# Cross attention with per-unit denominator sums on PE, key blocks inside the cross loop, and self-loop loads cut in pieces

### What is the reference?

```python
# self attention, 16 heads of 16
scores = einsum('bhid,bhjd->bhij', Q, K) / sqrt(16) + einsum('bhid,ijd->bhij', Q, rel_table[rel_idx])
x = layernorm(x + softmax(scores) @ V @ Wo + bo)
# cross attention, 16 heads of 64, 1024 context tokens
q = layer_norm(x) @ Wq;  k, v = split(layer_norm(context) @ Wkv);  k = apply_rope(k, cos, sin)
attn = softmax(clip(einsum('bhnd,bhsd->bhns', q, k) * 64 ** -0.5, -11.0, 11.0))
x = layernorm(x + einsum('bhns,bhsd->bhnd', attn, v).reshape(b, n, 1024) @ Wo + bo)
# mixture of experts: 8 experts, top 2, hidden 352, and a shared expert
x = layernorm(x + moe_forward(x))
```

### What was edited?

The denominators of the cross loop are formed in each unit: DVE adds the two token tiles of all four heads in one operation (`pairs`), and PE adds that over the partitions into one bank that stays open for a pass (`sums`). POOL adds nothing in the loop. ACT copies the output bank and the bank of the denominators to SBUF at the end of a pass (`take_sums`); DVE inverts and multiplies there. Value blocks 12 to 15 go between the loops, key blocks 12 to 15 into units 0, 2, 4 and 6 of the cross loop. In the self loop the loads of `stage_1`, `x_and_biases` and `w_o` leave POOL's queue for SyncE's, the first in four pieces, the second in two, behind the bias transfers of steps 1 to 7.

```diff
-    XS_BANKS, XO_BANKS, Y_BANK, QS_BANK = slice(0, 4), (4, 7), 5, 6
+    XO_BANK, Y_BANK, DEN_BANK, QD_BANK = 4, 5, 6, 7
...
-    UNITS = {0: 12, 1: 13, 2: 14, 3: 15}
-    Q_UNIT, SUM_UNIT, LAG = 2, 0, 1
+    UNITS = {0: 12, 2: 13, 4: 14, 6: 15}
+    HIGH_UNITS = {0: 10, 1: 11, 2: 12, 4: 13, 6: 14, 8: 15}
+    Q_UNIT, LAG = 2, 1
...
+    def keys_bank(i):
+        return Y_BANK if i in UNITS.values() else K_BANKS[i % 2]
...
+            if mm in (1, 2, 3, 4):
+                kv_, c = (1, 1, 0, 0)[mm - 1], (mm - 1) % 2
+                sp.wait_ge(clo_done, CT // 2)
+                sp.dma_start(stage_1[:, kv_, c], io["xWkv"][1, kv_, :, c]).then_inc(w_in[1][kv_], 16)
+            if mm == 5:
+                sp.dma_start(x_and_biases[:, 0:QT * D], io["x_and_biases"][:, 0:QT * D]).then_inc(xo_in, 16)
+            if mm == 6:
+                sp.dma_start(x_and_biases[:, QT * D:], io["x_and_biases"][:, QT * D:]).then_inc(xo_in, 16)
+            if mm == 7:
+                sp.wait_ge(rel_done, 1)
+                sp.dma_start(w_o[:], io["Wo"]).then_inc(wo_in, 16)
...
-        pool.dma_start(x_and_biases[:], io["x_and_biases"]).then_inc(xo_in, 16)
-        for kv_ in (1, 0):
-            pool.wait_ge(clo_done, CT // 2)
-            pool.dma_start(stage_1[:, kv_], io["xWkv"][1, kv_]).then_inc(w_in[1][kv_], 16)
-        pool.dma_start(w_o[:], io["Wo"]).then_inc(wo_in, 16)
...
-                for h in range(2):
-                    pool.tensor_tensor(acc_p[:, h], first[:, h], probs_2[:, b % PROBS, h], ALU.add).then_inc(accp_done, 1)
+        for i in range(min(UNITS.values()) - 2, PIECES):
+            keys(i)
+            low_key(i)
...
+        values(12)
+        values(13)
+        project_self(1)
+        values(14)
+        values(15)
         keys(10)
         keys(11)
-        project_self(1)
-        keys(12)
-        keys(13)
         turn_tokens()
-        keys(14)
         queries(0)
-        keys(15)
...
-                pe.wait_ge(rot_done, PIECES)
+                pe.wait_ge(rot_done, min(UNITS.values()))
             if p >= 2:
-                pe.wait_ge(rec_done, 2 * (p - 1))
+                pe.wait_ge(q2lo_done, p)
...
+            elif j == 0:
+                pe.wait_ge(o2_out, p)
...
-            for kk_ in range(2):
-                for h in range(XG):
-                    mm = pe.matmul(ps[h * XR:(h + 1) * XR, QS_BANK, 0:NQ], ones[:], sources[h // 2][:, h % 2, kk_ * NQ:(kk_ + 1) * NQ],
-                                   start=(first and kk_ == 0), stop=(last and kk_ == 1))
+            elif j == 0:
+                pe.wait_ge(den_out, p)
+            pe.wait_ge(add2_done, d + 1)
+            for h in range(XG):
+                mm = pe.matmul(ps[h * XR:(h + 1) * XR, DEN_BANK, 0:NQ], ones[:], pairs[:, d % 2, h], start=(j == 0), stop=(j == JS - 1))
+            mm.then_inc(sum_mm, 1)
...
-        PROJECTS = {2 * JS: 0, 3 * JS: 1}
+        PROJECTS = {2 * JS + 1: 0, 3 * JS: 1}
             if d >= LAG:
                 weigh(d - LAG)
+                sums(d - LAG)
             if d in UNITS:
-                values(UNITS[d])
-            if j == SUM_UNIT and 0 < p < XQ:
-                ...
-                sums(p - 1, (acc_p, acc_d))
+                keys(UNITS[d])
...
-        high_key(12)
         high_queries(0)
-        for i in range(13, PIECES):
-            high_key(i)
+        def take_sums(p):
+            act.wait_ge(sum_mm, (p + 1) * JS)
+            act.wait_ge(on_done, p)
+            act.copy(rec[:], ps[:, DEN_BANK, 0:NQ]).then_inc(den_out, 1)
+            if p >= 2:
+                act.wait_ge(proj_mm, p - 1)
+            act.copy(o_norm_2[:, p % 2].rearrange("p a n -> p (a n)"), ps[:, XO_BANK, :]).then_inc(o2_out, 1)
...
-                act.wait_ge((accp_done, accd_done)[a], (2 - a) * acc_count(b - PROBS))
+                act.wait_ge(add2_done, (b - PROBS) // 2 + 1)
             act.activation(probs_2[:, b % PROBS], ps[:, 2 * a:2 * a + 2, :], ACT.Exp, scale=XD ** -0.5).then_inc(exp2_done, 1)
+            if j == 0 and a and p:
+                take_sums(p - 1)
             if j == Q_UNIT and a and p + 1 < XQ:
                 high_queries(p + 1)
-            if a and d in UNITS:
-                values(UNITS[d])
+            if a and d in HIGH_UNITS:
+                high_key(HIGH_UNITS[d])
...
-            if a and j and d < ND - 1:
-                dve.tensor_tensor(acc_d[:], first[:], probs_2[:, b % PROBS], ALU.add).then_inc(accd_done, 1)
-            if p and a == 0 and j in (SUM_UNIT + 1, SUM_UNIT + 2):
+            if a:
+                dve.wait_ge(clip_done, b + 1)
+                if d >= 2:
+                    dve.wait_ge(sum_mm, d - 1)
+                both = probs_2[:, 2 * d % PROBS:2 * d % PROBS + 2].rearrange("p a h (k n) -> p (a h) k n", k=2)
+                dve.tensor_tensor(pairs[:, d % 2], both[:, :, 0], both[:, :, 1], ALU.add).then_inc(add2_done, 1)
+            if p and a == 0 and j in (1, 2):
                 invert(p - 1, j - 1)
...
+            if a and d - 1 in UNITS:
+                rotate(UNITS[d - 1])
```

More of the change, by code:

```diff
@@ L74 @@
 PROBS = 4
-ADDS = JS - 1
 NE, TOPK, HID = 8, 2, 352
@@ L240, in decoder_layer @@
         {"k_h1": ([P, 2 * QH, CS], F32R), "k_l1": ([P, 2 * QH, CS], F32R), "val_1": ([P, CT, HW], F32), "w_q": ([P, KC, INNER], F32), "q2": ([P, 2, 2, 2, NQ], F32R),
-         "probs_2": ([P, PROBS, 2, 2 * NQ], F32), "acc_d": ([P, 2, 2 * NQ], F32), "acc_p": ([P, 2, 2 * NQ], F32),
+         "probs_2": ([P, PROBS, 2, 2 * NQ], F32), "pairs": ([P, 2, XG, NQ], F32),
          "rec": ([P, NQ], F32), "o_norm_2": ([P, 2, 2, NQ], F32), "lat_t": ([P, KC, NQ], F32)},
@@ L244, in decoder_layer @@
     (kst, qst, r_sb, v, rel_x, bias, sc, probs_1, probs_t, o_1, w_o, k_h1, k_l1, val_1, w_q, q2,
-     probs_2, acc_d, acc_p, rec, o_norm_2, lat_t) = (places[n] for n in (
+     probs_2, pairs, rec, o_norm_2, lat_t) = (places[n] for n in (
          "kst", "qst", "r_sb", "v", "rel_x", "bias", "sc", "probs_1", "probs_t", "o_1",
-         "attn_wo", "k_h1", "k_l1", "val_1", "w_q", "q2", "probs_2", "acc_d", "acc_p", "rec", "o_norm_2", "lat_t"))
+         "attn_wo", "k_h1", "k_l1", "val_1", "w_q", "q2", "probs_2", "pairs", "rec", "o_norm_2", "lat_t"))
     early = w_o[:].rearrange("p g d -> p (g d)")
@@ L283, in decoder_layer @@
         "lat_mm latt_done x1b_done q2_mm q2hi_done q2lo_done s2_mm exp2_done clip_done pv2_mm")
-    accd_done, accp_done, den2_mm, rec_done, on_done, proj_mm, y2_mm = m.sems(
-        "accd_done accp_done den2_mm rec_done on_done proj_mm y2_mm")
+    add2_done, sum_mm, den_out, o2_out, rec_done, on_done, proj_mm, y2_mm = m.sems(
+        "add2_done sum_mm den_out o2_out rec_done on_done proj_mm y2_mm")
     xt_mm, xt_done, gate_mm, gexp_done, weight_done, wt_mm, wt_done, wb_mm, rt_done = m.sems(
@@ L360, in kk @@
         return half, g, quarter, part(k_hi), part(k_lo)
+    def keys_bank(i):
+        return Y_BANK if i in UNITS.values() else K_BANKS[i % 2]
     def queries_bank(p):
[L364 to L369, removed]
+        return QD_BANK if p else MISC
     def low_context(eng, i):
@@ L535, in _ @@
             low_key(i - 1)
-        pool.wait_ge(xo_in, 16)
+        pool.wait_ge(xo_in, 32)
         for t in range(QT):
             pool.tensor_tensor(x[:, t], x[:, t], b_o, ALU.add).then_inc(xb_done, 1)
-        pool.wait_ge(rel_done, 1)
-        pool.dma_start(w_o[:], io["Wo"]).then_inc(wo_in, 16)
         pool.memset(ones[:], 1.0).then_inc(consts, 1)
@@ L547, in _ @@
         split_keys_weights(1)
-        for i in range(CT, PIECES):
+        for i in range(CT, min(UNITS.values()) - 2):
             keys(i)
             low_key(i - 1)
-        low_key(PIECES - 1)
+        low_key(min(UNITS.values()) - 3)
         pool.wait_ge(norm_done, 2 * QT)
-        pool.wait_ge(xo_in, 16)
+        pool.wait_ge(xo_in, 32)
         for t in range(QT):
@@ L559, in _ @@
         loads += [(down[0:n, j], io["downT"][0:n, j], down_in) for j, n in enumerate(HCH)]
[L560 to L569, removed]
-                for h in range(2):
-                    pool.tensor_tensor(acc_p[:, h], first[:, h], probs_2[:, b % PROBS, h], ALU.add).then_inc(accp_done, 1)
[L572 to L579, removed]
+        for i in range(min(UNITS.values()) - 2, PIECES):
+            keys(i)
+            low_key(i)
+        pool.wait_ge(kk_mm, PIECES)
+        pool.wait_ge(vv_mm, PIECES)
+        for dst, src, sem in loads:
+            pool.dma_start(dst, src).then_inc(sem, 16)
+        pool.wait_ge(klo_done, PIECES)
         pool.wait_ge(pv2_mm, ND // 2)
@@ L647, in keys @@
             pe.wait_ge(clo_done, CT // 2 if half else quarter + 1)
-            if i >= 2:
+            if i in UNITS.values():
+                pe.wait_ge(vv_done, PIECES)
+                pe.wait_ge(rot_done, i)
+            elif i >= 2:
                 pe.wait_ge(rot_done, i - 1)
@@ L654, in keys @@
                     for n, (w, a) in enumerate(((w_hi, c_hi), (w_hi, c_lo), (w_lo, c_hi))):
```

(85 more changed lines are left out.)

### Where does the old version spend its time?

The page is one execution under the profiler, slowest core; times in us unless marked ns, Lnnn a source line. Parts: engine busy times, 40 slices in busy tenths (PEclk is TensorE's granted clock), DMA queues, the critical chain, the costliest instruction groups (busy, mean ns, idle before and its releaser), DMA issues.

```text
span 268.1 us, 6163 instructions; the slowest of 8 cores (263.5 to 268.1 us)
## 1 busy us (share of the span) xinstructions
PE 222.1 (83%) x2432; PEld 169.0 (63%) x2432; DVE 168.9 (63%) x301; ACT 124.1 (46%) x242; POOL 113.2 (42%) x124
## 2 busy tenths in 40 slices
PE   7847976959998799995296999979979978999980
PEld 7436755748886578784294677555646645766760
DVE  2457432656779866328944867788496388457565
ACT  1254645856898865511145543443234252023571
POOL 6232461521474703316389444556364058000460
PEclk9977798989999999999689999999979999999996
DMA  5999669885669730300000004052944300000001
GB/s 145 315 267 192 174 174 276 192 254 124 192 193 298 203 114 22 137 0 0 0 2 2 0 2 159 2 84 33 216 83 81 62 2 2 0 0 2 0 0 39
DMA packets 16331, 27.11 MB, mean 101 GB/s; under 512 B 1616, under 2 KB 12624, under 8 KB 16048
## 3 DMA queue, kind: packets, MB, share of 16 engines
q1 hardware_dynamic: 13520, 20.70, 27.6%
q0 software_dynamic: 2064, 4.98, 9.9%
q10 hardware_dynamic: 720, 1.05, 1.3%
HBM read 21.48 MB, written 6.55 MB: 105 GB/s over the span
## 4 chain that ended last, share of the span: by engine, by line
PE 50%; DMA 16%; DVE 12%; issue 8%; ACT 5%; POOL 4%; SPq 3%; DVEq 0%; ACTq 0%; POOLq 0%
DMA scratch_r<-r_sb 6%; PE ps L834 6%; PE ps L669 6%; PE ps L655 5%; PE ps L855 5%; PE ps L702 4%; DMA bias<-scratch_r 4%; PE ps L804 3%; POOL acc_p L571 3%; ACT probs L1179 3%; DMA scratch_q<-q_hl 3%; DMA qst<-scratch_q 3%; PE ps L716 2%; PE ps L882 2%; PE ps L946 2%
## 5 line engine op out<-in xcount | busy, mean ns | idle before, releaser
L1179 ACT ACTIVATE probs<-ps 128x1024 f32<-128x1024 f32 x32 | 31.4, 1023 | 33.5 <-PE ps L834 24.4
L1421 DVE TENSOR_SCALAR probs<-probs 128x1024 f32<-128x1024 f32 x32 | 29.9, 945 | 23.4 <-ACT probs L1179 23.2
L504 POOL TENSOR_TENSOR key<-rot_a,rot_b 128x256 f32<-128x256 f32 x16 | 11.7, 731 | 62.3 <-DVE rot_b L1294 62.3
L855 PE MATMUL ps<-probs,val 128*32 128x256 f32 x512 | 30.9, 382 | 0.6 <-DVE probs L1421 0.6
L1311 DVE CUSTOM_DVE_ANT_0 sc<-ps,bias 128x512 f32<-128x512 f32 x32 | 21.6, 683 | 14.3 <-DMA bias<-scratch_r 9.5
L834 PE MATMUL ps<-q,k_h 32*128 32x256 f32 x512 | 25.4, 290 | 5.8 <-ACT probs L1179 4.6
L571 POOL TENSOR_TENSOR acc_p<-acc_p,probs 128x512 f32<-128x512 f32 x14 | 20.7, 1495 | 17.8 <-DVE probs L1421 17.8
L834 PEld LDWEIGHTS ps<-q,k_h 32*128 32x128 f32 x512 | 19.3, 185 | 12.2 <-issue 7.2
L702 PE MATMUL ps<-ident,probs 128*128 128x128 f32 x128 | 20.0, 280 | 6.0 <-DVE probs_t L1319 5.8
L1091 ACT ACTIVATE probs<-sc,neg_max 128x512 f32<-128x512 f32 x32 | 23.2, 726 | 3.3 <-PE ps L702 2.8
L519 POOL TENSOR_TENSOR k_l<-key,k_h 128x512 fp32r<-128x512 f32 x16 | 20.4, 1275 | 7.0 <-ACT k_h L1070 7.0
(11 more groups left out here) (181 smaller groups left out, 518.5 us busy)
## 6 DMA issues: line engine op xcount, KB each, us to landing
scratch_r<-r_sb SPq DMA_DIRECT2D x12, 384.0 KB, 3.6
bias<-scratch_r SPq DMA_DIRECT2D x8, 384.0 KB, 4.0
bias<-scratch_r SPq DMA_DIRECT2D x8, 256.0 KB, 5.3
kst<-k_hl SPq DMA_DIRECT2D x12, 128.0 KB, 5.3
moe_up<-in_upT POOLq DMA_DIRECT2D x4, 352.0 KB, 5.5
ctx_in<-in_ctx SPq DMA_DIRECT2D x4, 256.0 KB, 8.8
stage<-in_xWkv SPq DMA_DIRECT2D x2, 512.0 KB, 10.7
trig<-in_trig SPq DMA_DIRECT2D x2, 512.0 KB, 10.1
```

The lines of the kernel that those rows point to most:

```text
L855: mm = pe.matmul(ps[h * XR:(h + 1) * XR, XO_BANKS[p % 2], part * NQ:(part + 1) * NQ], val[:, 2 * j + kk_, o:o + XR], probs_2[:, (2 * d + h ...
L1179: act.activation(probs_2[:, b % PROBS], ps[:, 2 * a:2 * a + 2, :], ACT.Exp, scale=XD ** -0.5).then_inc(exp2_done, 1)
L1421: dve.tensor_scalar(probs_2[:, b % PROBS], probs_2[:, b % PROBS], CLIP_HI, CLIP_LO, ALU.min, ALU.max).then_inc(clip_done, 1)
```

### How fast was the old version?

| what | value |
|---|---|
| median of 3 runs | 270.83 us (269.8 to 271.92) |
| profiled execution | 270.84 us, of which the slowest core's span is 268.1 us |
| spans of the 8 cores | 263.5 to 268.1 us, granted clock 0.939 to 0.959 |
| PE busy in the span | 222.1 us (83%) |
| DVE busy | 168.9 us (63%) |
| ACT busy | 124.1 us (46%) |
| POOL busy | 113.2 us (42%) |
| 150 to 160 us, in the cross loop | PE busy 10.00 us, DVE 7.57, ACT 4.57, POOL 4.94 |
| 190 to 200 us, in the cross loop | PE busy 7.80 us, DVE 8.31, ACT 4.00, POOL 6.25 |
| DVE idle before the self scores, ended by the bias transfers | 9.5 us |
| idle of PE before the turn of the tokens (L790) | 6.71 us, to 132.22 us |
| first scores of the cross loop (L834) | start at 139.84 us |
| last weighing of the cross loop (L855) | ends at 228.64 us |

### What was predicted before the run?

Around the cross loop three engines bind each other; PE at 80.6 and DVE at 81 us there were taken as 84. Gains of 2.5 + 4.8 - 0.5, near 7 us, gave 264.0 us, range 259.0 to 269.0 (8 in 10).

### Did it help?

The edit saved 5.0% of the run time.

The changed kernel takes 257.1 us (255.69 to 258.78, 4 runs) against 271.24 us before: 14.1 us less by the medians. The ratio is 0.950, with a 95% interval from 0.941 to 0.959; that is 13.6 us. The forecast was 264.0 us with a range of 259.0 to 269.0, so the direction was right and the size about half.

A forecast was written before the change was run, and what follows sets the result against it.

The forecast's parts named there:

- 4.8 us for the loop: Cross loop, first score to last weighing: 84 us taken for the changed kernel, against 88.8 us before.
- The sum of PE's work in the loop, 80.6 us: Cross loop: 65.8 us for 16 units, four key blocks 5.8, three query blocks 5.2, two projections 3.8.
- Two engines this close will stall each other, so I take 84 us: Cross loop: PE at 80.6 us and DVE at 81 us stall each other, so 84 us was taken.
- 81 us of work for DVE: Cross loop: clips and adds 64.6 us, rotations 5.2, reciprocals 5.7, normalising and low queries about 5.4.
- The waits on POOL's adds and on the reciprocals: Cross loop: ACT's exponentials held 8.9 us by POOL's sums, PE's query projection 3.9 us by reciprocals; both waits removed.
- Unit 0 starts 2.5 us earlier: Passage before the cross loop: without rotations in DVE's chain and the key block ahead of queries, about 2.5 us gained.
- the late first exponentials: Cross loop start: ACT kept by key blocks until 143.42 us, scores from 139.84; expected to follow the scores at once.
- A last add of 2.18 us ahead of the sums, plus 0.5 us: End of the cross loop: the last unit waits for an add ahead of its sums, costing 0.5 us.
- No net change from the loads in pieces: Self loop: pieces may ease early waits but share the round trips' queue; DVE's 9.5 us bias waits, no net change.
- The strongest way to the other side: 256 KB pieces add self-loop waits, and DVE full with 16 adds gives no cross-loop gain: about 274 us; slower 0.07.

### Why the forecast had the direction right and half of the size

The change took 14.1 us off 271.2 us. The main cause is the cross loop, which became 8.8 us shorter. Of these, 6.0 us come from forming the denominators in each unit, on DVE and PE and without POOL (with only the key and value blocks put back to their old places the loop took 80.9 us at the median of four cores, 79.6 to 81.6, against 86.9 before), and 2.8 us from the move of the blocks. PE is left with next to nothing to wait for (78.7 us busy of 80.2, against 78.6 of 89.2). The passage between the two attention loops gave 5.1 us, all of it by the move of the blocks: with them put back it took 26.7 to 27.6 us again, as before.

The forecast added 2.5 us for the passage, 4.8 us for the loop, took back 0.5 us at the end and nothing for the loads: 6.8 us. It fell short by 3.4 us for the stalls that it expected between DVE and PE, 2.6 us in the passage, and some 1.5 us in the sum of PE's work and at the end.

- **The sum of PE's work in the loop, 80.6 us: right within 2 us.** PE was busy for 78.7 us, and the loop from the first scores to the end of the last weighing took 80.0 us. The sums of a unit took 0.43 us, not 0.55, and a query block 1.92 us, not 1.73.
- **"Two engines this close will stall each other, so I take 84 us": the step that failed.** It rested on 81 us of work for DVE, from 16 adds at the 2.18 us and 32 clips at the 0.93 us that the trace of before showed. Both durations were those of an engine with a disturber beside it: POOL was adding in SBUF beside every one of the adds and many of the clips. The change takes POOL's adds out of the loop and leaves it the sums and low parts of key blocks, and the add takes 1.23 us as a rule (1.36 on average), the clip 0.79. DVE had 61.3 us of work, not 81. The control: with the blocks back in their old places and spare adds put on POOL, for which nobody waits, DVE's add went from 1.23 to 2.18 us at the median and the loop from 80.9 to 82.3 us. The Trainium skill, "SBUF — State Buffer", "Who interferes with whom", names the case of a DVE instruction with two SBUF inputs beside a GpSimd one that reads SBUF, and the medians agree. So the price was wrong twice: DVE had time to spare, and even a DVE slowed in eleven units cost 1.5 us there (0.7 to 2.7, by core), not 3.4.
- **The waits on POOL's adds and on the reciprocals as what the change removes: right, and worth more than was taken.** They are one chain and not two costs. With these spare adds, and ACT made to wait for them as before, the loop grew by 0.2 us on six of eight cores, and on the other two by a fall of the clock that came ahead of the first such wait; with the query projections waiting for the reciprocals on top it grew by 1.5 us more. In the kernel before PE was idle there for 1.9 us in each of two passes, and after the later one the granted clock fell from 1.00 to 0.50, for another 1.7 us. The forecast knew the idle time and left out its effect on the clock. Of the 6.0 us that the new denominators gave the loop, 1.5 us are POOL's adds beside DVE, some 0.2 ACT's wait for these adds, 1.5 the queries' wait for the reciprocals. The last 2.9 us were not isolated: no run shows their cause by itself, and the two traces put 2.7 of them in the one step between two weighings that has the longer idle time and the low clock.
- **Unit 0 starts 2.5 us earlier: the mechanism right, the size half.** It was 5.1 us from the same point of the self loop. The tokens were turned 2.6 us earlier. DVE's chain up to there became 5.3 us shorter, and the rotations are only half of that: without POOL's work on the keys beside them, small operations took 0.16 us in place of 0.65 to 0.73, and scalings of 128x256 took 0.41 us where some had taken 1.32; with the blocks put back it was 0.65 to 0.73 us again. The forecast had counted the rotations alone. A later start and key blocks ahead of the turn took back the rest. Behind the turn another 2.5 us went: no key block of 2.56 us stood ahead of the queries, and the value and key blocks kept PE busy up to the turn. The clock in the passage was 1.00, against 0.87 with 6.7 us of idle time before. The forecast had also seen the late first exponentials, without a term for them; PE waits 0.5 us for them now, against 2.3, and they are part of the 2.8 us.
- **A last add of 2.18 us ahead of the sums, plus 0.5 us: wrong, and small.** The stretch from the last weighing to the end became 0.4 us shorter.
- **No net change from the loads in pieces: wrong when they are made alone.** On the kernel before they bring 1.2% (0.5 to 1.8), about 3.2 us. In the profiled pair the self loop ended at the same 112.4 and 112.5 us on the slowest core, so there they show nothing, though at the median of the cores it ended 2.9 us earlier; in the five other kernels with the pieces the latest core was there at 109.7 to 110.9 us. The 9.5 us that DVE waited for the bias transfers were the most of any core; the others had 2.6 to 6.9. The stages of the pair already sum to the whole gain, so the 3.2 us cannot be laid on top of it; how much of the 14.1 us they carry stays open.
- **The strongest way to the other side, new waits in the self loop and a DVE full to the brim:** neither came. On the slowest core the self loop ended within 0.1 us of where it had, and DVE was busy for 61.3 of 80.2 us.

### What carries over to other kernels?

A duration read from a trace belongs to what ran beside it: before a change that silences an engine, take the durations of its neighbours from moments in which it is silent, here 1.23 and not 2.18 us, and 0.16 and not 0.73 us in the passage. When several waits form one chain back to the engine that sets the pace, price the idle time of that engine once, then add what its clock loses after it, and do not price the links. Here the sum of the pacing engine's work was the better forecast of the stage; check a second engine by its undisturbed time before adding anything for stalls.

### What did the runs show of the hardware?

- DVE's add of two SBUF operands, 128x1024 in 32 bits, has mostly one of two durations: 1.22 to 1.23 us where no addition of POOL's was under way as it began, 2.17 to 2.20 us where POOL's add had begun some 0.6 us earlier. Where it began 0.14 us before POOL's operation (at 143.84 us in the changed kernel), it kept its 1.23 us and POOL's took 2.23 us, against 1.29 for the same operation at 139.14 us. POOL's operations of 128x256 for the keys take 0.72 to 0.74 us between the loops and mostly 1.1 to 1.7 us in the cross loop of the changed kernel, where DVE adds and clips.
- A DVE operation of only 128x2 took 0.16 us with POOL idle and 0.65 to 0.73 us where it began up to 0.1 us after one of POOL's of 128x256, which takes 0.72 to 0.74 us itself.
- An idle time of PE as short as 1.93 us, in a loop that was otherwise full, was followed by some 3 us at a granted clock of 0.50. The like idle time one pass earlier, before 176.10 us, was not: the queries behind it took 1.99 us. In the kernel with ACT made to wait for spare adds, 2.25 us of idle time at the start of the loop were followed by a fall to 0.51 on two cores and by none on the other six. So such a price can't be read off the idle time alone.
- Cutting 1 MB of weight loads in four, and moving these and two loads of 512 KB to the queue of the round trips, shortened the kernel before by 1.2% although the pieces stand between those transfers.
